# Attention and expert layer: copies, reciprocals and counts taken off VectorE, jobs and transfers put in other places, two GpSimd drains added

## What was changed

- Slot table: H0, H1, LG and LOC of the batch before go one slot later (LOC from 13 to the head of 14).
- SyncE: the three transfers of the second half's maxima (`max_beside_q(s, c, 1)`) are issued before stack fill 2 of the next batch, not before fill 3. The ten zero fills, 3 in the prologue, 4 in the first step and 3 in the second, become 2 in the prologue and one at each of slots 7, 9, 11, 13 of the first two steps.
- ScalarE makes the rounded copy `hT_h`, not VectorE.
- VectorE: no copy of the latent reciprocals; the gates' reciprocal for the remote half alone, the local half going into the product ahead of the reciprocal of `fac`; the second norm of a middle step behind slot 8's jobs (GK, GV), not ahead of them.
- Routing: the running counts within the batch are three more TensorE matmuls on shifted views of the one-hots; VectorE keeps one sum over the batch, outside the chain.
- Epilogue: statistics per half, and a norm of fused operations whose first half needs no deviation.
- GpSimd: a drain at the start of the last step, and one at expert 13.
- Experts: all row transposes are of 128 rows, the lower 64 rows of the third tile being blanked once.

```diff
-    9: ["C.R1", "D.H0"],
-    10: ["C.R2", "L.LT1", "D.H1"],
-    11: ["C.R3", "D.LG"],
-    12: ["C.PR0"],
-    13: ["C.PR1", "D.LOC"],
-    14: ["L.LT2", "C.PR2", "C.PR3"],
+    9: ["C.R1"],
+    10: ["C.R2", "L.LT1", "D.H0"],
+    11: ["C.R3", "D.H1"],
+    12: ["C.PR0", "D.LG"],
+    13: ["C.PR1"],
+    14: ["D.LOC", "L.LT2", "C.PR2", "C.PR3"],
...
                         mm(r[:, 0:NT * E], tri[:, :], oh[:, :, :], start=True, stop=False)
-                        mm(r[:, 0:NT * E], ones_b[:, :], seen[:, 0:NT, :], start=False, stop=True).then_inc(ring_full, 1)
+                        for n in range(1, NT):
+                            mm(r[:, 0:NT * E], ones_b[:, :], oh_after[:, NT - 1 - n:2 * NT - 1 - n, :], start=False, stop=False)
+                        mm(r[:, 0:NT * E], ones_b[:, :], bc(seen[:, :].unsqueeze(1), [P, NT, E]), start=False,
+                           stop=True).then_inc(ring_full, 1)
...
+                        act.wait_ge(hT_ready.sem, hT_ready.at(b, k + 1))
+                        nc.scalar.activation(hT_h[:, k, :], hT[:, k, :], ACT.Copy).then_inc(hTh_ready.sem, 1)
...
-                        dve.wait_ge(hT_ready.sem, hT_ready.at(b, k + 1))
-                        v.tensor_copy(hT_h[:, k, :], hT[:, k, :]).then_inc(hTh_ready.sem, 1)
...
-                        v.reciprocal(gates[p][:, :, :], gates[p][:, :, :]).then_inc(gate_ready.sem, 1)
+                        v.reciprocal(gates[p][:, :, H:2 * H], gates[p][:, :, H:2 * H]).then_inc(gate_ready.sem, 1)
...
-                        chained(v.tensor_reduce(rstat[:, 1, t, :], sr[:, t, :, 0:seen_latents(t)], AX_X, ALU.add), r_chain, b, 2 * t + 1)
-                        chained(v.reciprocal(rstat[:, 2, t, :], rstat[:, 1, t, :]), r_chain, b, 2 * t + 2)
-                        v.tensor_copy(rstat[:, 1, t, :], rstat[:, 2, t, :]).then_inc(rinv_ready.sem, 1)
+                        chained(v.tensor_reduce(rstat[:, 1, t, :], sr[:, t, :, 0:seen_latents(t)], AX_X, ALU.add), r_chain, b, t + 1)
+                        v.reciprocal(rstat[:, 2, t, :], rstat[:, 1, t, :]).then_inc(rinv_ready.sem, 1)
...
-                        chained(v.reciprocal(fac[:, 0, :, :], r4[:, :, :, HD]), lt_chain, b, 2 * g + 1)
-                        chained(v.tensor_tensor(fac[:, 1, :, :], fac[:, 0, :, :], gates[p][:, :, 4 * g:4 * g + 4], ALU.mult),
-                                lt_chain, b, 2 * g + 2)
+                        chained(v.tensor_tensor(fac[:, 0, :, :], r4[:, :, :, HD], gates[p][:, :, 4 * g:4 * g + 4], ALU.mult),
+                                lt_chain, b, 2 * g + 1)
+                        chained(v.reciprocal(fac[:, 1, :, :], fac[:, 0, :, :]), lt_chain, b, 2 * g + 2)
...
                             add_residual(dve, v, b, j)
+                            last_stats(b, j)
...
+                    def last_stats(b, j):
+
+                        dve.wait_ge(x1_ready.sem, x1_ready.at(b, j + 1))
+                        for t in (2 * j, 2 * j + 1):
+                            v.bn_stats(ln_raw[:, t, :], x1[:, t, :]).then_inc(ln2_chain.sem, 1)
+                        if j == 1:
+                            v.memset(ln_ve[:, :], EPS).then_inc(ln2_chain.sem, 1)
+                            dve.wait_ge(ln2_chain.sem, ln2_chain.at(b, NT + 1))
+                            for t in range(NT):
+                                v.bn_aggr(ln_mv[:, t, :], ln_raw[:, t, :]).then_inc(ln2_chain.sem, 1)
+                            dve.wait_ge(ln2_chain.sem, ln2_chain.at(b, 2 * NT + 1))
+                            v.tensor_tensor(ln_ve[:, :], ln_ve[:, :], ln_mv[:, :, 1], ALU.add).then_inc(var2_ready.sem, 1)
+
+                    def last_norm(b):
+
+                        for t in range(NT):
+                            v.scalar_tensor_tensor(h2[:, t, :], x1[:, t, :], ln_mv[:, t, 0:1], mod_bc[:, 1, :], ALU.subtract, ALU.mult
+                                                   ).then_inc(h2s_ready.sem, 1)
+                        dve.wait_ge(rstd2_ready.sem, rstd2_ready.at(b, 1))
+                        for t in range(NT):
+                            dve.wait_ge(h2s_ready.sem, t + 1)
+                            last = v.scalar_tensor_tensor(h2[:, t, :], h2[:, t, :], ln_rs[:, t:t + 1], mod_bc[:, 2, :], ALU.mult, ALU.add)
+                            if t % 2:
+                                last.then_inc(h2_ready.sem, 1)
 
...
-                                route_chain, b, 5)
-                        if not is0(b):
-                            chained(v.tensor_copy(seen[:, 0, :], seen[:, NT, :]), route_chain, b, 6)
-                        else:
-                            chained(v.memset(seen[:, 0, :], 0.0), route_chain, b, 6)
-                        for t in range(NT):
-                            last = v.tensor_tensor(seen[:, t + 1, :], seen[:, t, :], oh[:, t, :], ALU.add)
-                            if t < NT - 1:
-                                chained(last, route_chain, b, 7 + t)
-                            else:
-                                last.then_inc(oh_ready.sem, 1)
+                                oh_ready, b, 1)
+                        if job.kind != "epi":
+                            v.tensor_reduce(oh_sum[:, :], oh[:, :, :].rearrange("p t e -> p e t"), AX_X, ALU.add).then_inc(oh_sum_ready.sem, 1)
...
-                            if kind == "mid":
-                                second_norm(s - 1)
...
+                        if slot == GATES and kind == "mid":
+                            second_norm(s - 1)
...
+                        if slot == 0 and kind == "last":
+                            g.drain()
...
-                                    if m == 3 and kind != "pro":
+                                    if m == 2 and kind != "pro":
                                         max_beside_q(s, c, 1)
                                     fill_stack(b, p, m)
...
-                                    zero_slots(sp, range(3))
-                                elif kind == "first":
-                                    zero_slots(sp, range(3, 7))
-                                elif is1(s):
-                                    zero_slots(sp, range(7, N_ZERO))
+                                    zero_slots(sp, range(2))
+                        if slot in (7, 9, 11, 13) and (kind == "first" or is1(s)):
+                            sp.wait_ge(s2_full.sem, s2_full.at(s, slot))
+                            zero_slots(sp, [2 + 4 * s + (slot - 7) // 2])
...
-                        if not (isinstance(e, int) and e == 0):
+                        if isinstance(e, int) and e == 0:
+                            pe.wait_ge(lower_blank, 2)
+                        else:
                             pe.wait_ge(xt_split.sem, xt_split.at(e - 1, KD))
                         for k in range(KD):
                             for i, (s0, n) in enumerate(ST):
-                                last = mm(XT[k][:, s0:s0 + n], xg[p][0:n, i, k * P:(k + 1) * P], ident[0:n, 0:n],
+                                last = mm(XT[k][:, s0:s0 + P], xg[p][:, i, k * P:(k + 1) * P], ident[:, :],
                                           start=True, stop=True, is_transpose=True)
                         last.then_inc(xt_full.sem, 1)
...
+                    for i in range(2):
+                        v.memset(xg[i][SR[2]:P, 2, :], 0.0).then_inc(lower_blank, 1)
...
+                        if kind == "noload" and p == 1:
+                            g.drain()
```

More of the change, by code:

```diff
@@ L306, in adaln_moe_kernel @@
             rt = sb("rt", [P, 8, NT])
-            oh = sb("oh", [P, NT, E], BF16)
-            seen = sb("seen", [P, NT + 1, E], BF16)
+            oh_after = sb("onehots_behind_zeros", [P, 2 * NT - 1, E], BF16)
+            oh = oh_after[:, NT - 1:2 * NT - 1, :]
+            seen, oh_sum = sb("seen", [P, E], BF16), sb("oh_sum", [P, E])
+            oh_sum_ready = Signal(sem("onehot_sum_ready"), 1, 1)
             slot_i = [sb(f"slot_i{i}", [P, NT], I32) for i in range(2)]
@@ L341, in adaln_moe_kernel @@
             h2n_ready, h2_ready, h2t_ready = sig("h2_norm_ready", 2), sig("h2_ready", 2), sig("h2_t_ready", 2)
+            h2s_ready = sig("h2_scaled", NT)
             lg_ready, lge_ready, oh_ready, slot_ready = sig("lg_ready", 1), sig("lg_exp_ready", 1), sig("onehot_ready", 1), sig("slot_ready", 1)
@@ L363, in adaln_moe_kernel @@
             gate_chain, mx_chain = sig("gate_chain", 1), sig("max_chain", 8)
-            r_chain, lt_chain = sig("r_chain", 2 * NT), sig("lt_chain", 8)
+            r_chain, lt_chain = sig("r_chain", NT), sig("lt_chain", 8)
             rmax_chain = sig("r_max_chain", NT)
-            ln2_chain, route_chain = sig("ln2_chain", 2 * NT + 1), sig("route_chain", 13)
+            ln2_chain, route_chain = sig("ln2_chain", 2 * NT + 1), sig("route_chain", 8)
             add_chain = sig("modulate_chain", 2)
@@ L958, in job_LG @@
                         chained(v.tensor_tensor(oh[:, :, :], cand[:, :, :], bc(rt[:, 1, :].unsqueeze(2), [P, NT, E]), ALU.is_equal),
```

(38 more changed lines are left out.)

## The program it belongs to

```python
# x: 8 batches x 512 tokens x 256, 16 heads of 16; 16 experts of 256 -> 1024 -> 256, capacity 320
sa, ca, ga, sb, cb, gb = modulation(silu(c) @ wmod)
h = layernorm(x) * (1 + ca) + sa
Q, K, V = h @ wq, h @ wk, h @ wv                      # per head
local = softmax(Q K^T / 4 within a window of 64) V
GQ, GK, GV = h @ wgq, pool8(h @ wgk), pool8(h @ wgv)  # 8 latent heads, 64 latents
rem = softmax(GQ GK^T / 4, latents seen so far) GV @ r_out_w
gl, gr = sigmoid(Q . gate_local_w), sigmoid(Q . gate_remote_w)
x = x + ga * ((gl * local + gr * rem) @ w_out)
h = layernorm(x) * (1 + cb) + sb
probs = softmax(h @ gate_w.T); expert = argmax(probs)
location = cumsum(one_hot(expert)) - 1                # kept only if < 320
x = x + gb * probs[expert] * (relu(h_e @ w1[e]) @ w2[e])
```

## Where the time went without the edit

| | |
|---|---|
| time, median of 3 runs | 818.64 us (817.42 to 821.68) |
| profiled execution | 814.6 us, span 812.9 us |
| attention steps and epilogue | 0 to about 534 us |
| experts' matmuls | 537.5 to about 798 us |
| busy | PE 688.8 us (85%), DVE 562.5 (69%), ACT 342.6 (42%), POOL 348.0 (43%) |

### Its profile

One profiled execution on the slowest core, in us unless ns is written; L12 is line 12 of the kernel. 1 busy time (PEld: TensorE's weight loads), 2 busy tenths in 40 slices (PEclk: granted clock), 3 DMA queues, 4 the chain that ended last, 5 costly groups with the idle time before them and its releaser, 6 DMA issues. The chain is left out here.

```text
span 812.9 us, 22679 instructions
## 1 busy us (share of the span) xinstructions
PE 688.8 (85%) x9045; PEld 584.3 (72%) x9045; DVE 562.5 (69%) x1545; ACT 342.6 (42%) x722; POOL 348.0 (43%) x354
## 2 busy tenths in 40 slices
PE   4687879889889898999899875249999999999992
PEld 4465657657667677677677654249999999999992
DVE  6837657777978977888869574357667757765751
ACT  3203434344444443444445342046456546645630
POOL 3202014334335435343344343204766765676673
PEclk9858989899999999999999999569999999999996
DMA  8583794855335236144243236165676667566310
GB/s 220 158 186 91 189 189 123 202 150 145 109 127 145 89 126 185 57 141 140 101 119 91 102 131 200 56 205 169 217 216 205 225 200 224 185 225 202 99 61 26
DMA packets 98891, 122.57 MB, mean 151 GB/s; under 512 B 8813, under 2 KB 87752, under 8 KB 98802
## 3 DMA queue, kind: packets, MB, share of 16 engines
q1 hardware_dynamic: 92146, 103.42, 45.1%
q0 software_dynamic: 6656, 17.89, 6.0%
HBM read 64.31 MB, written 28.45 MB: 114 GB/s over the span
## 5 line engine op out<-in xcount | busy, mean ns | idle before, releaser
L807 ACT ACTIVATE p_t<-bank 128x512 f32<-128x512 f32 x128 | 76.4, 598 | 170.5 <-PE bank L644 170.5
L1590 DVE SCALAR_TENSOR_TENSOR h_l<-bank,h_h 128x320 fp32r<-128x320 f32 x128 | 62.6, 489 | 77.0 <-ACT h_h L1551 72.5
L1179 POOL TENSOR_TENSOR parts<-rest,parts 128x512 bf16<-128x512 f32 x32 | 37.2, 1164 | 116.0 <-DVE parts L871 116.0
L993 DVE TENSOR_REDUCE nmx<-bank 128x4 f32<-128x384 f32 x128 | 67.6, 553 | 25.0 <-PE bank L612 24.3
L1474 PE MATMUL bank<-h_h,w_h 128*128 128x320 f32 x256 | 80.7, 315 | 0.8 <-issue 0.4
L1474 PE MATMUL bank<-xt_h,w_h 128*128 128x320 f32 x256 | 79.9, 312 | 1.5 <-DVE xt_l L1585 1.5
L1474 PE MATMUL bank<-xt_h,w_l 128*128 128x320 f32 x256 | 79.7, 311 | 0.0
L1474 PE MATMUL bank<-xt_l,w_h 128*128 128x320 f32 x256 | 79.7, 311 | 0.0
L1474 PE MATMUL bank<-h_l,w_h 128*128 128x320 f32 x256 | 79.1, 309 | 0.0
L1474 PE MATMUL bank<-h_h,w_l 128*128 128x320 f32 x256 | 79.0, 309 | 0.0
L642 PE MATMUL bank<-mask_k,ident_b 128*128 128x512 bf16 x128 | 51.2, 400 | 22.8 <-DMA q_stack_or_weights<-mx_t 17.5
(11 more groups left out here) (232 smaller groups left out, 1921.9 us busy)
## 6 DMA issues: line engine op xcount, KB each, us to landing
q_stack_or_weights<-in_L_ffn_w SPq DMA_DIRECT2D x32, 1024.0 KB, 7.2
q_stack_or_weights<-parts SPq DMA_DIRECT2D x96, 128.0 KB
k_stack<-parts SPq DMA_DIRECT2D x96, 128.0 KB, 2.4
expert_in<-zero SPq DMA_DIRECT2D x10, 1030.0 KB, 13.0
residual<-expert_in SPq DMA_DIRECT2D x16, 259.0 KB
xin<-in_L_attn_x SPq DMA_DIRECT2D x8, 512.0 KB, 4.0
rows<-in_L_attn_x SPq DMA_DIRECT2D x8, 512.0 KB, 3.7
out_rows<-rows SPq DMA_DIRECT2D x8, 512.0 KB, 3.6
```

The source lines that it names most:

```text
L807: nc.scalar.activation(p_t[slot % NPT][:, :], S2[slot % 2][:, :], ACT.Exp).then_inc(exp_ready.sem, 1)
L993: v.tensor_reduce(nmx[:, :, h], S1[n % 2][:, 0:NT * SEEN].rearrange("p (t j) -> p t j", t=NT), AX_X, ALU.max, negate=True).then_inc(s1_fre ...
L1179: g.tensor_tensor(parts[m][:, 2, :], rest[m % 2][:, :], parts[m][:, 1, :], ALU.subtract).then_inc(p3_ready.sem, 1)
L1590: v.scalar_tensor_tensor(h_l[:, m, :], UP[m % NU][:, 0:CAP], 0.0, h_h[:, m, :].bitcast(F32), ALU.max, ALU.subtract).then_inc(h_split.sem, 1)
```

## Expected

TensorE was taken as the busiest engine in attention, losing time to waits, and never idle in the experts. Gains of 12 + 5 + 3 + 3 + 2 + 1 = 26 us gave 793 us, range 784 to 805.

## On the chip

Change in run time: -3.3%.

The changed kernel took 791.40 us, the median of 4 runs (788.35 to 792.94), against 818.03 us for the kernel before (812.98 to 821.68, 4 runs). The ratio is 0.9674 with a 95% interval of 0.9613 to 0.9735. The profiled execution took 788.35 us, its span is 786.6 us.

The account below looks back on a forecast made before the run.

Parts of the forecast that it names:

- The maxima's copies: Attention steps: copies issued 3.8 us earlier, ahead of the stack fill, save 12 of the 17.5 us TensorE waits for them.
- Less work on VectorE: Attention steps: VectorE loses 2.8 us of work a step, relieving part of the score matmuls' 15.5 us wait: 3 us.
- The drains: GpSimd: the drain late in the experts lies beside busy matmuls; the shorter end of the kernel gives 1 us.
- The experts' transposes: Experts: 128-row transposes avoid two weight-load holds of 0.17 us each, 0.34 us times 15 experts: 5 us.
- The epilogue: Last batch's tail: h2 transposes start about 2 us earlier and the one-hot sums' 1 us leaves the chain: 3 us.
- The zero fills: First two attention steps: spreading the zero fills gains 2 us.
- The slower way to run: All eight steps: later fills and ScalarE's longer way to hT delay next projections and scores: 824 us; slower given 0.02.

## Looking back

### Why the prediction was right, and where its terms were wrong

The forecast was 793 us, with a sum of 26 us gained; 791.40 us was measured, 26.6 us less than before. The direction and the sum held. Of the six terms that made it, one was far too small, one too small, one too large, one of about the right size but for another reason, one nearly right, and one stays open.

**The main cause.** The gain has two halves. Of the 26.3 us between the two profiles, 14.4 come outside the attention steps: 8.4 us from GpSimd's drains (10.4 to 3.7 us from the last scatter's start to the end, 14.4 to 12.7 us between the routing and the experts), 3.6 us in the experts, 2.6 us in the epilogue, less 0.2 us in the tail. The other 11.9 us come in the attention steps, and they are joint. Moving the maxima's copies alone gave 819.96 against 819.51 us, nothing; taking that one move out of the changed kernel cost 2.0%, some 17 us. Profiles from one chip say the same of the time at VectorE's last add of the attention parts: 505.2 us with the attention code of before, 491.9 us with the changed kernel less its drains, 505.1 us with all of the change but the copies' move, 497.5 us with all but VectorE's relief. Without the copies' move the rest of the change gains nothing there. These times carry some luck of the single profile: the kernel before reached that add at 496.0 us in its own profile and at 505.2 us with nothing but the drains added.

Steadier are five middle steps, measured from one latent output projection to the fifth behind it, though the attention code of before still took 274.0 us in one profile and 278.0 us in another:

| kernel | five middle steps, us |
|---|---|
| before | 274.0 |
| before, drains alone | 278.0 |
| before, maxima's copies moved alone | 278.0 |
| changed | 270.5 |
| changed, no drains | 271.9 |
| changed, slots and norm back | 271.9 |
| changed, VectorE's work back | 275.5 |
| changed, maxima's copies back | 281.8 |

The partner that makes the copies' move pay looks to be the relief of VectorE more than the later slots. The kernel before with the move alone and the changed kernel with the old slots and norm have the same slots and nearly the same wait for the latent keys (9.2 and 8.8 us in five steps), yet the second takes 6.1 us less there. Only 1.8 us of this are shorter waits for maxima and latent keys; the rest was not traced. The medians on one chip, 819.96 and 798.45 us, leave about the same, 7 us, when the 14.4 us outside the attention steps are taken off. The kernel before with the move and the relief and nothing else was not run.

**The maxima's copies, 12 us of the 17.5 us that TensorE waited for them.** In the finished kernel the size is about right, by luck in part. The forecast read all 17.5 us as one wait, for the second half of the heads in eight steps. The trace shows 12.3 us of it, in six steps; the other 5.2 us are two waits for the first half's copies, which the change does not move, and such a wait of 6.2 us remains. All of the 12.3 us are gone, and putting the copies back cost 13 us between the first and the last of the latent keys' matmuls. The step that failed besides is the argument that a wait seen in the trace is worth its length by itself, with VectorE's slack as the only reserve. Two waits lay side by side in the middle steps: TensorE stood 1.8 us a step for the copies at slot 8's first mask matmul, and meanwhile VectorE finished second norm and latent keys, for which TensorE would have stood next. With the copies alone moved, 9.1 us of waits for them in five steps became 9.2 us of waits for the latent keys. A wait hidden behind another has next to no row: the one for the latent keys shows 0.7 us in the kernel before. The whole change takes both waits away, as its second norm stands behind the latent keys, but the second one is worth little by itself. With norm and routing jobs back in their old slots the wait for the latent keys was back, 10.8 us in six steps, but the kernel was only 0.7% slower (798.45 us, with 819.51 us for the kernel before beside it), with intervals that overlap, and within 1.4 us in the middle steps: the later slots bring a new wait of 1 us a step for the location counts' bank, and the waits for the maxima are longer with them (9.3 against 6.7 us in five steps).

**Less work on VectorE, 3 us.** Mis-sized: with the hT copy, the copied and whole reciprocals and the running counts put back, the kernel was 1.3% slower, about 10 us by the ratios and 7.1 us by the stretches of the profiles. I expected the gain as shorter waits of the score matmuls for the maxima. Those waits grew, from 15.5 to 18.0 us, and were 20.0 us with the work put back. The relief shows instead in the middle steps (five took 275.5 us with the work put back) and in the stretch from the last of the latent keys' matmuls to VectorE's last add of the attention parts, 66.9 us long against 70.9 us with the work put back.

**The drains, 1 us.** The step that failed: I looked for the drain's cost beside the matmuls, found none, and gave the end a token microsecond, though the row of the last scatter at 802.50 us and the span of 812.9 us show 10.4 us there with hardly any work in them. Both drains taken out cost 1.0% by the ratios, with intervals that overlap, and put alone into the kernel before they gave 1.1% by the ratio and 0.7% by the medians (815.04 against 820.60 us). The profiles are clearer: the end took 10.4 us in all three without drains and 3.7 or 3.8 us in all five with them. The passage from the last routing scatter to the experts' first load, 6.2 us before and 4.1 us after, is the same effect, which the forecast did not see at all.

**The experts' transposes, 5 us.** Mis-sized: 0.34 us an expert was read rightly as the hold of two 64-row weight loads, and it is gone, but the period fell only by 0.23 us, from 15.92 to 15.69 us, since the weight loads now stand for 0.29 us ahead of the matmuls on h, where they stood for 0.07 us before. From the first to the last row transposes 3.6 us were gained. No run took this part out alone. Six whole-height loads followed one another in 0.69 us without a gap, beside matmuls that the profile shows in flight (their ends are modelled), and a gap of 0.17 us stood only ahead of loads of 64 rows. The Trainium skill, "TensorE: Matmul & The Clock Gate", section "The mechanism", says that TensorE pulls a weight load ahead of matmuls in flight when it targets other rows of the array or the background weight buffer, and in a list below that it overlaps "only when row_grp differs". The trace agrees with the first and not with the second, as these loads and matmuls all use the whole height.

**The epilogue, 3 us.** Nearly right: 27.2 us from the last add to the last routing instruction became 24.6 us. The h2 transposes start 15.1 us behind the last add, not 16.4 us, so 1.3 us earlier where 2 were forecast, and the way from them to the end is 1.3 us shorter where 1 was. No run took this part out alone.

**The zero fills, 2 us.** Open: not isolated. The output projection of the latent part came at 177.17 us in the second step before, at 171.4 us after, but at 177.86 us in the run without drains, which has the same code there, so single profiles do not tell it. At the head of the changed kernel's second step the wait of 6.2 us for the first half's copies remains; these three took 6.36 us to issue, not 2.1 us, right behind three zero fills. With the copies' move alone, the fills still in one group, they took 7.51 us right behind four fills, so spreading the fills did not take this away. The Trainium skill's "DMA: Bandwidth & Descriptors", section "Issuing engines are not separate DMA queues", says that all transfers run on the same 16 DMA engines and interleave. That the fills hold up the copies fits this, but no run isolates it.

**The slower way to run** that the forecast named, that later stack fills and ScalarE's copy would hold up the next batch's projections, did not come: VectorE waits 1.1 us a step for ScalarE's copy, yet five middle steps took 270.5 us after and 274.0 us before.

So the sum came out right though its parts did not: the drains' 8.4 us stood in the forecast as 1, and the joint 11.9 us of the attention steps as 17 (12 for the copies, 3 for VectorE, 2 for the fills). That these errors cancelled is luck.

### What to carry to other kernels

A wait is worth its length only if nothing else ends just behind it: before a wait is priced, ask what the same engine needs next and when its maker is done. Changes that gain nothing alone can pay together, so test them by taking one out of the finished kernel as well as by putting one into the old one. Look at the time behind the last useful instruction, and if indirect transfers of GpSimd lie behind the block, let it drain once where it has nothing urgent to do.

### What the runs showed of the hardware that was not expected

The end of a block of instructions took longer where more indirect transfers of GpSimd had been issued since the last drain. In the experts 96 were issued, and the drain at expert 13 leaves 15 to the end: 10.4 us became 3.7 us. In attention 32 were issued and 8 are left: 6.2 us became 4.1 us. If the time goes with their number, it is 0.08 us for each of 81 transfers and 0.09 us for each of 24; that is an estimate, as each place was measured with two counts only. The cost does not vanish but moves: in the changed kernel GpSimd's next instruction at expert 13 ends about 7 us later than one expert period after the one before it, where nothing waited for it. What the drain does in that time was not measured.

TensorE also stood for nothing that the profile names in the first two steps, where most transfers run: ahead of two mask matmuls for 5.3 us in all and of a score matmul for 2.8 us before, and 4.3 us ahead of two score matmuls after. Such waits lie at other places in each profile, the same code included; their cause is open.
